# Whole expert rows in one load each, and a new order of steps in the last attention round and in layer 1

### Which function is being tuned?

```
xn = layernorm(x)
x  = x + attn16(xn) + ternary_ffn(xn)              # layer 0: 16 heads of 128, causal softmax; exact gelu between two ternary products
xn = layernorm(x)
x  = x + retention(xn) + moe(xn)                   # layer 1
retention: q, k, v from rmsnorm(xn) @ ternary qkv_w.T; 16 heads of 16, chunks of 128 tokens
  scores = (q k^T) * decay mask;  o = scores v + (q * decay) S;  S = decay * S + k^T v
  out = rmsnorm(rmsnorm(o)) @ ternary proj_w.T
moe: top 8 of 32 experts by softmax; each expert belongs to one of 8 groups, w_tg[t, g] = sum of its chosen weights
  gu = gate_up_proj[dominant_experts]   # 8 x 192 x 256      dn = down_proj[dominant_experts]   # 8 x 256 x 96
  out[t] = sum_g w_tg[t, g] * (silu(gate) * up) @ dn[g].T
```

### What does the change do?

- Gate and up weights: one load per expert, in which each of 64 partitions takes three rows, instead of two loads per expert; a new view (of_expert) undoes the order of columns that follows. The expert numbers are loaded at the start, and all eight are read into registers before the loads, instead of one read per turn of a loop.
- Last round: F0, F1 and the gelu move from step 14 to behind the value products AV11; E5 goes into step 18; D0 to D2 become WD0 to WD2 in step 1 of layer 1; the decay masks of ScalarE are made in quarters.
- Layer 1: VectorE normalises three tiles of four instead of two; queries and keys are spread in halves of a chunk, and the first two tiles are stacked after the first half.
- Steps: AT1 and OT come earlier, and the last step begins with its scores, in a buffer of their own (masked_last). VectorE reads OC before ScalarE, and GpSimd's norm factor comes after the next KV.

```diff
+        lgT_place = m.next
         lgT = [m.take(f"lgT{c}", [P, CH]) for c in range(NCH)]
-        m = Memory(nc, qk1_place, vv_place)
+        m = Memory(nc, lgT_place, vv_place)
         actw1 = m.take("actw1", [P, G * I])
...
+        m = Memory(nc, vv_place, prob_place)
+        masked_last = m.take("masked_last", [P, H1, P])
...
-        LAST_BESIDE = {**BESIDE, 13: ["E0"], 14: ["F0", "F1"], 15: ["E1", ("AV11", 0, 2)], 16: ["E2", ("AV11", 2, 4)],
-                       17: ["E3"], 18: ["E4", ("AV11", 4, 6), ("AV11", 6, 8)]}
-        LAST_TILES = ["V0", "Q10", "K10", "V1", "K11", "Q11", "V2", "Wo", "V3", "AV01", "FT", "AV00", "E0", "F0", "F1", "E1",
-                      "E2", "E3", "E4", "AV11"]
-        LAST_TILE_BANKS = [0, 1, 0, 1, 0, 1, 0, 1, 1, 0, 0, 1, 4, 0, 5, 4, 6, 7, 4, 1]
-        AFTER_LAST = ["AV10", "O2", "O3", "TQ0", "TQ1", "H0", "H1", "O0", "O1", "TQ2", "TP", "FP", "E5", "GT", "D0", "D1", "D2"]
-        BANKS_LAST = [5, 2, 3, 6, 7, 0, 4, 1, 5, 2, 3, 6, 7, 0, 4, 2, 3]
+        LAST_BESIDE = {**BESIDE, 13: ["E0"], 15: ["E1", ("AV11", 0, 2)], 16: ["E2", ("AV11", 2, 4)],
+                       17: ["E3"], 18: ["E4", "E5", ("AV11", 4, 6), ("AV11", 6, 8)]}
+        LAST_TILES = ["V0", "Q10", "K10", "V1", "K11", "Q11", "V2", "Wo", "V3", "AV01", "FT", "AV00", "E0", "E1",
+                      "E2", "E3", "E4", "E5", "AV11"]
+        LAST_TILE_BANKS = [0, 1, 0, 1, 0, 1, 0, 1, 1, 0, 0, 1, 4, 5, 6, 7, 4, 5, 1]
+        AFTER_LAST = ["F0", "F1", "AV10", "O2", "O3", "TQ0", "TQ1", "H0", "H1", "O0", "O1", "TQ2", "TP", "GT", "FP"]
+        BANKS_LAST = [0, 6, 5, 2, 3, 6, 7, 0, 4, 1, 5, 2, 3, 4, 6]
...
 
-            r, late_ = i - 1, projections(1) if i == 1 else [None] * 4
+            r, late_, down_ = i - 1, [None] * 4, [None] * 3
+            if i == 1:
+                late_, down_ = projections(1), ["WD0", "WD1", "WD2"]
             moe = [f"{n}_{i}" if i < NT else None for n in ("GU0", "GU1", "GU2", "GU3")]
             at0, at1, dn = [f"{n}_{i - 1}" for n in ("AT0", "AT1", "DN")]
             oc, st, ot, po = [f"{n}_{r - 1}" if r else None for n in ("OC", "ST", "OT", "PO")]
             kv, s0, s1, s2, s3 = [f"{n}_{r}" for n in ("KV", "SC0", "SC1", "SC2", "SC3")]
             if i < NT:
-                names = [moe[0], moe[1], oc, st, kv, at0, late_[0], late_[1], moe[2], late_[2], late_[3], s0, s1, at1, moe[3],
-                         s2, s3, ot, dn, po]
+                names = [moe[0], moe[1], oc, st, kv, at0, at1, *down_, late_[0], late_[1], moe[2], ot, late_[2], late_[3], s0, s1,
+                         moe[3], s2, s3, dn, po]
             else:
-                names = [oc, st, kv, at0, s0, s1, s2, s3, at1, ot, f"OC_{r}", dn, po, f"OT_{r}", f"PO_{r}"]
+                names = [s0, s1, s2, s3, oc, st, kv, at0, at1, f"OC_{r}", ot, dn, po, f"OT_{r}", f"PO_{r}"]
             return [name for name in names if name]
...
+        def of_expert(src, up):
+
+            return src[:, 0:2 * I2].rearrange("p (j e m i) -> p e m j i", j=3, e=2, m=2)[:, :, up, :, :]
...
+            sp.dma_start(dom[:], dominant.rearrange("(a g) -> a g", a=1)).then_inc(dom_in, 16)
...
+            sp.wait_ge(dom_in, 16)
+            experts = [sp.value_load(dom[0:1, g:g + 1], min_val=0, max_val=E - 1) for g in range(G)]
+            store_tern1(PAIRS - 1)
             sp.wait_ge(g_ready, last_round.ready("V3"))
-            sp.dma_start(dom[:], dominant.rearrange("(a g) -> a g", a=1)).then_inc(dom_in, 16)
-            sp.dma_start(mg_i[:], merge.partition_broadcast(P)).then_inc(gate_in, 16)
-            sp.dma_start(graw[:], gate_w).then_inc(gate_in, 16)
-            store_tern1(PAIRS - 1)
-            sp.wait_ge(dom_in, 16)
             sp.wait_ge(s_ready, 2 * NT * (PAIRS - 1) + NT)
 
 
-            with sp.Fori(0, G // 2) as n:
-                for odd in range(2):
-                    e = sp.value_load(dom[0:1, bass.ds(2 * n + odd, 1)], min_val=0, max_val=E - 1)
-                    cut = I2 - P if odd else P
-                    first_rows = gate_up[bass.ds(e, 1), 0:cut, :].rearrange("a r d -> r a d")
-                    last_rows = gate_up[bass.ds(e, 1), cut:I2, :].rearrange("a r d -> r a d")
-                    at = raw_gu[:, bass.ds(3 * n + odd, 1), :]
-                    after = raw_gu[:, bass.ds(3 * n + odd + 1, 1), :]
-                    sp.dma_start(at[P - cut:P] if odd else at, first_rows).then_inc(gu_in, 16)
-                    sp.dma_start(after if odd else after[0:I2 - cut], last_rows).then_inc(gu_in, 16)
+            for g, e in enumerate(experts):
+                half_ = slice(64 * (g % 2), 64 * (g % 2) + 64)
+                sp.dma_start(raw_gu[half_, 3 * (g // 2):3 * (g // 2) + 3, :],
+                             gate_up[bass.ds(e, 1)].rearrange("a (p j) d -> p (a j) d", j=3)).then_inc(gu_in, 16)
...
-            with sp.Fori(0, G) as n:
-                e = sp.value_load(dom[0:1, bass.ds(n, 1)], min_val=0, max_val=E - 1)
-                sp.dma_start(raw_dn[:, :, bass.ds(n, 1), :],
+            for g, e in enumerate(experts):
+                sp.dma_start(raw_dn[:, :, g:g + 1, :],
...
-            def spread(c):
+            def spread(c, rest):
+                half_ = CH // 2
                 for part, copies in enumerate(("hhl", "hlh")):
                     sp.wait_ge(r_dve, r1.read(f"KA1{c}" if part else f"QA1{c}"))
                     for n, which in enumerate(copies):
-                        dst = bass.AP(scratch.tensor, scratch.offset + part * D * 3 * TOK + n * TOK + c * CH,
-                                      [[3 * TOK, P], [P * 3 * TOK, 2], [1, CH]])
-                        sp.dma_start(dst, stag["hl".index(which)][:, 2 * part:2 * part + 2, :].bitcast(F32)).then_inc(qk_out, 16)
-                sp.wait_ge(qk_out, 96 * (c + 1))
+                        dst = bass.AP(scratch.tensor, scratch.offset + part * D * 3 * TOK + n * TOK + c * CH + rest * half_,
+                                      [[3 * TOK, P], [P * 3 * TOK, 2], [1, half_]])
+                        src = stag["hl".index(which)][:, 2 * part:2 * part + 2, rest * half_:(rest + 1) * half_].bitcast(F32)
+                        sp.dma_start(dst, src).then_inc((qk_out, qk_rest_out)[rest], 16)
+
+            def spread_done(c, rest):
+                sp.wait_ge((qk_out, qk_rest_out)[rest], 96 * (c + 1))
...
-            spread(0)
+            spread(0, 0)
+            spread_done(0, 0)
             stack(0)
             stack(1)
-            spread(1)
+            spread(0, 1)
+            spread_done(0, 1)
+            spread(1, 0)
+            spread(1, 1)
             stack(2)
+            spread_done(1, 0)
+            spread_done(1, 1)
...
+                    if name != "KV_0":
+                        norm_factor(int(name[3:]) - 1)
                 if name[:2] == "OC":
                     normed(int(name[3:]))
+            norm_factor(NT - 1)
...
-            high(["AV10", "TQ0", "TQ1", "H0", "H1", "TQ2", "TP"], r)
+            high(["F0", "F1", "AV10"], r)
             make_decays()
             decay_masks(0)
-            high(["E5", "GT", "D0", "D1", "D2"], r)
+            high(["TQ0", "TQ1", "H0", "H1"], r)
+            decay_masks(1)
+            high(["TQ2", "TP", "GT"], r)
...
                 elif name[:2] == "OC":
+                    act.wait_ge(r_dve, r1.read(name))
...
+                if name[:2] == "OC":
+                    square_sum(int(name[3:]))
...
                 low(finished(2 * NT - 1, r), r)
                 for s in range(2 * NT - LAG, 2 * NT):
                     low_p(u, s)
-                    if r is last_round and s == 2 * NT - 1:
-                        ffn(u, r, 0)
                     low(finished(s + LAG, r), r)
 
...
             u, r = PAIRS - 1, last_round
             heads(u, r)
+            ffn(u, r, 0)
             ffn(u, r, 1)
             ffn(u, r, 2)
             low(["AV10"], r)
@@ -1241,16 +1255,15 @@
             low(["H0", "H1", "O0", "O1"], r)
             tile_sums(range(4), "O1")
             half_stats(0)
+            low(["GT"], r)
             ffn_out(u, r)
             tile_sums(range(7, NT), "FP")
             half_stats(1)
-            low(["E5", "GT"], r)
             for c in range(NCH):
                 dve.wait_ge(sums_done, 1 + c)
-                for t in range(4 * c, 4 * c + 2):
+                for t in range(4 * c, 4 * c + 3):
                     nc.vector.tensor_scalar(x2[:, t, :], acc[:, t, :], mv[:, t, 0:1], rows[:, 0, t:t + 1],
                                             ALU.subtract, ALU.mult).then_inc(x2_dve, 1)
-            low(["D0", "D1", "D2"], r)
             link(nc.vector.memset(top[:], 0.0))
...
-                if name in L1.read_by_act:
+                if name in L1.read_by_act and name[:2] != "OC":
                     dve.wait_ge(r_act, r1.acted(name))
                 else:
                     dve.wait_ge(r_ready, r1.ready(name))
...
                     j = int(name[2])
```

(107 more changed lines are left out.)

2 lines of the change are left out of this document (removed).

### Where does the old version spend its time?

How to read it: one execution, slowest core, us unless ns; L and a number is a source line. 1 busy time by engine, 2 the same in 40 slices (tenths; PEclk the granted TensorE clock), 3 DMA queues, 4 the chain that set the end, 5 groups by cost and what they waited for, 6 DMA issues and landing times.

```text
span 757.1 us, 13939 instructions
## 1 busy us (share of the span) xinstructions
PE 691.3 (91%) x4418; PEld 608.1 (80%) x4418; DVE 521.6 (69%) x1162; ACT 381.6 (50%) x832; POOL 199.7 (26%) x307
## 2 busy tenths in 40 slices
PE   3599999999999999999999999999958696999996
PEld 2388788888888888888888788888847685999896
DVE  5776678767677866777776678767646785556644
ACT  3556637645564665466455636745544571223222
POOL 2323103301420241133023104302323454123113
PEclk9789999999999999999999999999979787999999
DMA  8400100010010001001000100100032029833510
GB/s 277 152 2 15 60 1 14 20 39 0 14 59 0 0 21 52 0 14 54 5 0 14 59 0 14 31 0 1 21 98 56 1 103 211 194 49 50 76 31 14
DMA packets 38141, 34.49 MB, mean 46 GB/s; under 512 B 4930, under 2 KB 34402, under 8 KB 37858
## 3 DMA queue, kind: packets, MB, share of 16 engines
q1 hardware_dynamic: 38114, 34.15, 17.5%
HBM read 24.18 MB, written 9.96 MB: 45 GB/s over the span
## 4 chain that ended last, share of the span: by engine, by line
PE 74%; DVE 14%; ACT 4%; issue 3%; SPq 2%; DMA 2%; POOL 1%; DVEq 0%; POOLq 0%
PE gp L1408 11%; PE gp L1409 10%; PE gp L1410 10%; PE tp L1414 8%; PE sc L1463 5%; PE sc L1458 4%; PE sc L1459 4%; PE tp L1747 3%; PE gp L1414 2%; DVE masked L1301 2%; PE tp L1532 2%; PE tp L1408 2%; PE tp L1410 2%; PE tp L1409 2%; PE sc L1461 1%
## 5 line engine op out<-in xcount | busy, mean ns | idle before, releaser
L681 POOL TENSOR_SCALAR prob<-prob,rinv 128x1024 f32<-128x1024 f32 (+7 forms) x128 | 95.9, 751 | 218.7 <-DVE rinv L1113 218.7
L839 ACT ACTIVATE prob<-sc,nmax 128x1024 f32<-128x1024 f32 (+7 forms) x128 | 95.3, 745 | 86.3 <-DVE nmax L1108 86.3
L1108 DVE TENSOR_REDUCE nmax<-sc 128x1 f32<-128x1024 f32 (+7 forms) x128 | 96.5, 754 | 56.4 <-PE sc L1463 55.3
L1414 PE MATMUL tp<-ident,prob 128*128 128x128 f32 x576 | 83.9, 275 | 3.4 <-DVE pT1l L1121 2.7
L1414 PEld LDWEIGHTS tp<-ident,prob 128*128 128x128 f32 x576 | 68.4, 141 | 11.8 <-DVE pT1l L1121 5.4
L848 ACT ACTIVATE pT1h<-tp 128x512 fp32r<-128x512 f32 (+3 forms) x128 | 59.4, 517 | 27.2 <-PE tp L1414 27.2
L1121 DVE TENSOR_TENSOR pT1l<-tp,pT1h 128x512 fp32r<-128x512 f32 (+3 forms) x128 | 69.1, 581 | 3.3 <-ACT pT1h L848 2.8
L1408 PE MATMUL gp<-pT1h,vh 128*128 128x512 f32 (+2 forms) x128 | 50.0, 391 | 0.7
L848 ACT ACTIVATE pT0h<-tp 128x512 fp32r<-128x512 f32 (+1 forms) x64 | 27.4, 439 | 42.6 <-PE tp L1414 42.2
L1409 PE MATMUL gp<-pT1l,vh 128*128 128x512 f32 (+2 forms) x128 | 46.1, 360 | 0.0
L1410 PE MATMUL gp<-pT1h,vl 128*128 128x512 f32 (+2 forms) x128 | 45.9, 359 | 0.0
(11 more groups left out here) (477 smaller groups left out, 2080.6 us busy)
## 6 DMA issues: line engine op xcount, KB each, us to landing
qk_scratch<-stagh SPq DMA_DIRECT2D x8, 512.0 KB, 7.7
st_q<-qk_scratch SPq DMA_DIRECT2D x16, 192.0 KB, 5.2
st_k<-qk_scratch SPq DMA_DIRECT2D x16, 192.0 KB, 5.8
raw_q<-in_L_attn_W_Q_dram SPq DMA_DIRECT2D x8, 256.0 KB, 2.7
raw_k<-in_L_attn_W_K_dram SPq DMA_DIRECT2D x8, 256.0 KB, 2.8
raw_v<-in_L_attn_W_V_dram SPq DMA_DIRECT2D x8, 256.0 KB, 3.1
raw_q<-in_L_attn_W_O_dram SPq DMA_DIRECT2D x8, 256.0 KB, 2.6
qk_scratch<-stagl SPq DMA_DIRECT2D x4, 512.0 KB, 7.5
```

The costliest lines, as they stand in the source:

```text
L681: nc.gpsimd.tensor_scalar(prob[s % 4][:, 0:w], prob[s % 4][:, 0:w], rinv[:, s % 4:s % 4 + 1], 1.0, ALU.mult, ALU.mult).then_inc(pn_done, 1)
L839: nc.scalar.activation(prob_view(prob[s % 4], TILE[s]), score_view(sc[s % 2], TILE[s]), ACT.Exp, bias=nmax[:, s % 4:s % 4 + 1], accum_out= ...
L1108: nc.vector.tensor_reduce(nmax[:, s % 4:s % 4 + 1], score_view(sc[s % 2], i), AX.X if i < 4 else AX.XY, ALU.max, negate=True).then_inc(max ...
L1414: last = nc.tensor.transpose(g[:, k * P:(k + 1) * P], b, idn)
```

### How fast was the old version?

| | |
|---|---|
| time, median of 3 runs | 759.71 us (758.11 to 760.26) |
| the profiled execution: its own time | 758.9 us |
| the profiled execution: span | 757.1 us |
| busy: TensorE, VectorE, ScalarE, GpSimd | 91%, 69%, 50%, 26% |
| TensorE busy and granted clock, 560 to 580 us | 15.32 of 20 us, 0.76 |
| 580 to 590 us | 6.06 of 10 us, 0.83 |
| 590 to 600 us | 9.29 of 10 us, 0.82 |
| 600 to 610 us | 5.76 of 10 us, 0.69 |
| 630 to 640 us | 3.49 of 10 us, 0.55 |
| 640 to 740 us | between 9.14 and 10.00 of each 10 us, 0.93 to 1.00 |

### What was predicted before the run?

TensorE was taken to bound the kernel nearly everywhere, with gains only where it stands still. The terms 8.9 - 4 + 3 + 2 + 2 + 5, about 17 us, plus a little for the clock, gave 742 us, range 733 to 750.

### What happened to the run time?

Faster: a run takes 2.7% less time than it did.

The changed kernel takes 739.18 us (median of 4 runs, 737.92 to 739.62) beside 759.81 us of the kernel before in the same comparison; the ratio is 0.973, 95% interval 0.971 to 0.9749. It is 20.6 us faster, inside the predicted range of 733 to 750 us and 2.8 us from the predicted 742.

What follows compares the result with a forecast made beforehand.

Steps and rivals of the forecast that it cites:

- The wait of 8.9 us for the gate-and-up weights would go: Before the expert transposes of the last round: eight loads without reads between them land near 552 us; the whole 8.9 us goes.
- The gelu behind the value products would give back 4 us: End of last round: the later gelu chain has less work beside it; TensorE's 3.9 us wait stays or grows, 4 us lost.
- Expert transposes, down transposes and masks out of the turn: 3 us: Turn to layer 1: expert transposes, down transposes and half of the masks leave it, an estimated 3 us gain.
- Half a chunk of queries and keys sent ahead of the first stacks, and the down transposes in its shadow: 4 us: Layer 1 start: half-chunk spread cuts the 5.37 us transfer by about 2 us; down transposes in the 7.5 us wait gain 2 more.
- The steps and the end: 5 us, no more, as VectorE is nearly as busy: Layer 1 steps: earlier AT1 and OT cut most of 3.6 us, scores first in the last step most of 2.8; 5 us together.
- The way to end slower: Gelu chain gives back 8.9 us; strided writes and held OC bank add 1 us to seven steps; 763 us, slower 0.04.

### Why was the prediction right, and where its terms were not?

The main cause of the 20.6 us is dead time of TensorE that two parts of the change removed, about 10 us each. The expert loads alone, put into the kernel before, took 9.9 us off (758.37 to 748.43 us). The old order of steps 1 to 7, put back into the changed kernel, cost 9.9 us (739.18 to 749.03 us). The smaller parts nearly cancel: a shorter turn to layer 1 and a shorter end, against two parts that cost time.

- **The wait of 8.9 us for the gate-and-up weights would go.** Right, and in the main by the cause given, the read of an expert number ahead of each load. With sixteen loads in the old shape, but the expert numbers already in registers, TensorE did not wait either: the loads went out in 9.3 us in place of 16.8. What made them late was the loop, with its read of an expert number and its addresses in each turn (the two were not parted), and not the number or the size of the loads. They also began 2.6 us earlier, which the prediction did not name.
- **The gelu behind the value products would give back 4 us.** Right. Back in softmax step 14 it made the kernel 735.37 us, 2 to 4 us less than the change, and the 3.4 us wait for the hidden layer's transposes disappeared. Behind the value products there is only about 5 us of other products to cover the chain of gelu, statistics, normalising and quantising, which runs from 570.4 us to 578.8 us. From the expert transposes to the transposes of the hidden layer the move cost 2.5 to 4.1 us (20.6 us with the gelu in step 14, 23.1 to 24.7 us behind). What the prediction did not see is where the wait of 3.9 us in the kernel before came from: 3.0 us of it went with two operations of VectorE that took 2.24 and 2.25 us beside GpSimd's clearing of st_q, and 0.75 us each once the change had moved the clearing. That hid part of what the move cost.
- **Expert transposes, down transposes and masks out of the turn: 3 us.** Right in size: from the transposes of the hidden layer to the routing logits the time fell from 18.4 to 15.0 us, and with the loads alone changed it stayed at 18.6. Which of the moves made it was not taken apart.
- **Half a chunk of queries and keys sent ahead of the first stacks, and the down transposes in its shadow: 4 us.** Wrong in sign; this step failed. The last transfer of the half chunk did fly in 2.74 us in place of 5.37, and the stacks were waited for 2.2 us in place of 7.5. But the prediction looked only at the reader of the halves, and not at who needs the staging buffer back. SyncE issued the second half behind eight stack loads, it landed at 628.1 us, ScalarE waited 15.1 us for it (3.8 before), and TensorE got a wait of 7.3 us that it had not had. From the logits to the first OC the kernel lost 4.2 us; with whole chunks put back it took 735.03 us, and that stretch was 4.8 us shorter. What the down transposes did there was not taken apart. The Trainium skill, "DMA: Bandwidth & Descriptors", section "Queues, rings and completion order", says that each DMA engine takes the descriptors of a ring in order. The trace agrees as far as it goes: the first stacks were there at 619.7 us and the half issued behind them at 628.1 us, but the order of issue alone could give that too.
- **The steps and the end: 5 us, no more, as VectorE is nearly as busy.** Wrong in size, and the reason given was a misreading: VectorE is busy 9.5 of a step's 15.3 us. With AT1 and OT early enough a step went to 14.0 us, in which TensorE has no gap, 1.3 us less, and the stretch with step 1 gained about 3 us more. The waits that the profile named, 0.9 us per step, are about TensorE's idle time (busy 14.50 of 15.34 us), but its busy time shrank too, to 14.00 us for the same 108 products, and the prediction had no term for that. A 256-column product lasts 0.28 us while the next starts 0.12 us behind it, so a product that nothing follows at once counts longer; that this is the 0.5 us is likely and not shown. Of the end, the scores first gave 1.4 us by the trace, 1.9 us by the median and 3.5 us by the ratio.
- **The way to end slower**, at about 763 us: a gelu chain that gives back all 8.9 us, strided expert writes and OC's bank held longer in each of seven steps, 1 us a step. It did not come. The strided writes took 341 ns in place of 310, which is 0.25 us of VectorE per step (8 x 31 ns), and VectorE has time to spare. Nor do its own terms make 763 us: with the forecast's other gains kept, 8.9 - 8.9 + 3 + 2 + 2 + 5 - 7 is 5 us of gain, about 755 us.

The total came out at 739 us for the predicted 742, and that is in part luck, since errors of some 5 to 8 us cancel. Up to the transposes of the hidden layer the forecast was 4.9 us of gain and the trace shows 9.5 (0.7 of them ahead of all changed loads); from the logits to the first OC it was 4 us of gain and came to 4.2 us of loss; for the steps and the end it was 5 us and came to 10.4. Only the turn, 3 us forecast and 3.4 measured, agrees by itself. The two parts that cost time suggest a kernel without them; they were not taken away together, so their joint worth is open.

### What carries over to other kernels?

A loop that reads a number, works out addresses and then issues a load goes at the pace of that work; read all numbers ahead, and the loads go out faster (here 9.3 us for sixteen in place of 16.8). When a transfer out of a staging buffer is split so that its first reader can start early, look at the buffer's next writer as well: it waits for the last piece, and here that piece stood behind the first reader's loads. In a loop bound by one engine, the waits with a name are a lower bound of what a better order can give (0.9 us named, 1.3 us won per step); put each small producer one product earlier than its reader needs it, and see whether the engine's gaps close. When one operation takes much longer in one place than in all others, look at what runs beside it before you move the work around it.

### What did the runs show of the hardware that was not expected?

A wait of TensorE costs more than its length. Behind the wait of 8.9 us for the expert weights, in the kernel before, TensorE's granted clock was 0.50 from 564 to 568 us and 0.59 from 568 to 570 us, and the eight products of the feed-forward took 3.3 us (566.64 to 569.95). With the loads alone changed there was no such wait, the clock was 1.00, and the same eight took 1.9 us (557.38 to 559.32). After the 3.4 us wait for h the transposes of h took up to 421 ns each and 256-column products behind them 0.41 us, at a granted clock of 0.50 to 0.55 (578.9 to 582.5 us), and 0.28 us at 1.00 from there on; where that wait did not occur the transposes took 272 ns, with the clock at 1.00 from 570 to 580 us. After the 7.3 us wait the clock was 0.51 (629.7 to 633.8 us); it had been down since the shorter wait for the stacks ahead of it (0.57 from 619.7 to 622.6 us). 0.50 is the lower of the clock's two levels, 1.2 of 2.4 GHz. The Trainium skill, "TensorE: Matmul & The Clock Gate", section "What's actually happening", names the same two levels, and the trace agrees with 0.50 and 1.00.

Two like operations of VectorE on h (128x1024, f32) took 2.24 and 2.25 us while GpSimd cleared st_q (583.75 to 587.84 us), in the kernel before, and 2.23 and 2.25 us in the one with the loads alone changed, which has the clearing in the same place. In the seven other rounds of these kernels, and in every run with the clearing moved, they took 0.74 to 0.76 us. No run changed only the clearing, so that it is the cause is likely and not shown.

Halving the transfers out of the staging buffer did not halve the time of the whole chunk: the last transfers of the two halves took 2.74 us and, beside the stack loads, 6.73 us in flight (chain of the kernel after), that of a whole chunk 6.60 us (with whole chunks put back) and 5.37 us (before).
